# Two mixture-of-experts stages: the second half's routing and sort issued between the expert units of the first half

## What was changed

The routing and the sort of each engine are cut into small steps (Python generators). `weave` runs one sequence and issues steps of another between its steps, at places given by a list: step i of the side sequence goes ahead of step `at[i]` of the main one. In both mixtures the second half's routing and sort are issued in this way between the expert units of the first half; in the first mixture the norm and the transposes of the second half are issued between the sort steps of the first half. To have PSUM banks for both, the units' transposes use bank 0 alone and their results bank 1 alone (each was alternating between two), routing uses banks 6 and 7, and the sort of the two halves uses banks 4 and 5, and 6 and 7. The buffers of the sort's distances and 0/1 matrices (`ab`, `hot`) grow from 4 to 8 tiles, and ScalarE's copies of sorted rows lag by 3 or 4 pairs of tiles in place of 1. The units' owners and the slots of the gather are worked out before the sort of the first half.

```diff
+def run(steps):
+
+    for _ in steps:
+        pass
+
+
+def weave(main, side, at, until=None):
+
+
+    done = 0
+    for n, _ in enumerate(main):
+        while done < len(at) and at[done] <= n:
+            next(side, None)
+            done += 1
+        if n == until:
+            return
+
+
+def spread(first, steps, count):
+
+    return [first + i * steps // count for i in range(count)]
 
...
@@ -904,9 +929,9 @@
         self.blk = sb("blk", [P, 3, E])
         self.own = sb("own", [P, NBLK, E])
         self.ownf = sb("ownf", [P, NBLK])
-        self.slotf, self.mid = sb("slotf", [P, 4, TH]), sb("mid", [P, 2, TH])
+        self.slotf, self.mid = sb("slotf", [P, 4, TH]), sb("mid", [P, PARTS, 2, TH])
         self.bits = sb("bits", [P, 3, 2, TH], I32)
-        self.ab, self.hot = sb("ab", [P, 4, TS]), sb("hot", [P, 4, TS])
+        self.ab, self.hot = sb("ab", [P, NH, TS]), sb("hot", [P, NH, TS])
 
...
+    def turn_tensor(self, pe, part):
 
         ps, K = self.ps, self.K
         for k in range(4 * part, 4 * part + 4):
             pe.wait_ge(self.normed, k // 2 + 1)
-            if k >= 2:
+            if k % 4 >= 2:
                 pe.wait_ge(self.tr_ev, k - 1)
             for u in range(4):
                 i = 8 * (k % 4) + 2 * u
-                ins = pe.transpose(ps[:, k % 2, u * P:(u + 1) * P],
+                ins = pe.transpose(ps[:, 6 + k % 2, u * P:(u + 1) * P],
                                    self.XN[part][:, i:i + 2].rearrange("p t c -> p (t c)"), K["ident"][:])
...
         for i in range(TH):
-            pe.wait_ge(self.tr_ev, 4 * part + i // 8 + 1)
             half = slice(i % 2 * C, (i % 2 + 1) * C)
-            ins = pe.matmul(ps[:, 2 + i % 2, i // 2 * E:(i // 2 + 1) * E],
+            ins = pe.matmul(ps[:, 6 + i % 2, i // 2 * E:(i // 2 + 1) * E],
                             self.XT[half, i // 8, i // 2 % 4 * P:(i // 2 % 4 + 1) * P], self.gw[half], start=True, stop=True)
-        ins.then_inc(self.lg_mm, 1)
-        between()
-
+            if i == TH - 1:
+                ins.then_inc(self.lg_mm, 1)
+            if i % 8 == 7:
+                yield
+
...
+    def sort_bank(self, t):
+
+        return 4 + 2 * (t // TH) + t // 2 % 2
+
+    def sort_tensor(self, pe, part):
+
+        pe.wait_ge(self.placed, part + 1)
         for t in range(part * TH, (part + 1) * TH):
             pe.wait_ge(self.hot_out, t + 1)
-            if t % 2 == 0 and t >= 4:
+            if t % 2 == 0 and t % TH >= 4:
                 pe.wait_ge(self.xs_out, t // 2 - 1)
             for s in range(SB):
                 c0 = t % 2 * SB * C + s * C
-                ins = pe.matmul(ps[0:SBT, 4 + t // 2 % 2, c0:c0 + C], self.hot[:, t % 4, s * SBT:(s + 1) * SBT],
+                ins = pe.matmul(self.ps[0:SBT, self.sort_bank(t), c0:c0 + C], self.hot[:, t % NH, s * SBT:(s + 1) * SBT],
                                 self.XN[part][:, t % TH], start=True, stop=True)
             ins.then_inc(self.sorted, 1)
-        pe.wait_ge(self.xs_out, (part + 1) * TH // 2)
+            if t % TH == TH - 1 and part == 0:
+                pe.wait_ge(self.xs_out, TH // 2)
+            yield
 
...
@@ -1046,11 +1086,11 @@
 
         def turn(n):
 
-            if n >= 2:
-                pe.wait_ge(self.xc_out, n - 1)
+            if n >= 1:
+                pe.wait_ge(self.xc_out, n)
             pe.wait_ge(self.x_in[n % 4], 16 * (n // 4 + 1))
             for s in range(2):
-                ins = pe.transpose(ps[:, n % 2, s * P:(s + 1) * P], self.xb[:, n % 4, s * P:(s + 1) * P], K["ident"][:])
+                ins = pe.transpose(ps[:, 0, s * P:(s + 1) * P], self.xb[:, n % 4, s * P:(s + 1) * P], K["ident"][:])
             ins.then_inc(self.turned, 1)
...
@@ -1071,13 +1111,13 @@
 
         def down(n, found):
 
-            if n >= 2:
-                pe.wait_ge(self.y_out, n - 1)
+            if n >= 1:
+                pe.wait_ge(self.y_out, n)
             pe.wait_ge(self.prod, n + 1)
             for b in range(UNIT):
                 for half in range(2):
                     c0 = (2 * b + half) * C
-                    ins = pe.matmul(ps[:, 6 + n % 2, c0:c0 + C], self.hid[:, n % 2, b, half],
+                    ins = pe.matmul(ps[:, 1, c0:c0 + C], self.hid[:, n % 2, b, half],
                                     self.WR[:, bass.ds(found[b], 1), 2 * HID:WC], start=True, stop=True)
...
+            act.copy(self.XT[:, k % 4], self.ps[:, 6 + k % 2, :]).then_inc(self.tr_ev, 1)
+            yield
+
+    def exp_scalar(self, act, part):
+
         act.wait_ge(self.exp_in, part + 1)
         act.activation(self.mx[:, part, 3], self.mx[:, part, 2], ACT.Exp).then_inc(self.exp_out, 1)
+        yield
+
+    def sort_scalar(self, act, part, lag):
 
         def rows(pair):
             act.wait_ge(self.sorted, 2 * pair + 2)
             for t in (2 * pair, 2 * pair + 1):
                 if t >= NX:
                     act.wait_ge(self.scattered[t % NX], 16 * (t // NX))
-            act.copy(self.xs[:, 2 * pair % NX:2 * pair % NX + 2].rearrange("p t c -> p (t c)"), ps[0:SBT, 4 + pair % 2, :]
-                     ).then_inc(self.xs_out, 1)
+            act.copy(self.xs[:, 2 * pair % NX:2 * pair % NX + 2].rearrange("p t c -> p (t c)"),
+                     self.ps[0:SBT, self.sort_bank(2 * pair), :]).then_inc(self.xs_out, 1)
         act.wait_ge(self.chosen, part + 1)
         for t in range(part * TH, (part + 1) * TH):
-            if t >= 4:
-                act.wait_ge(self.hot_out, t - 3)
-            act.activation(self.ab[:, t % 4], self.K["slots"][:], ACT.Abs, bias=self.mid[:, 0, t % TH:t % TH + 1]
+            if t >= NH:
+                act.wait_ge(self.hot_out, t - NH + 1)
+            act.activation(self.ab[:, t % NH], self.K["slots"][:], ACT.Abs, bias=self.mid[:, part, 0, t % TH:t % TH + 1]
                            ).then_inc(self.apart, 1)
-            if t % 2 and t % TH > 2:
-                rows(t // 2 - 1)
-        rows((part + 1) * TH // 2 - 1)
+            if t % 2 and t % TH > 2 * lag:
+                rows(t // 2 - lag)
+            yield
+        for pair in range((part + 1) * TH // 2 - lag, (part + 1) * TH // 2):
+            rows(pair)
+            yield
...
@@ -1129,7 +1186,7 @@
             act.wait_ge(self.turned, n + 1)
             if n >= 2:
                 act.wait_ge(self.up, n - 1)
-            act.copy(self.xc[:, n % 2].rearrange("p s n -> p (s n)"), ps[:, n % 2, 0:2 * P]).then_inc(self.xc_out, 1)
+            act.copy(self.xc[:, n % 2].rearrange("p s n -> p (s n)"), ps[:, 0, 0:2 * P]).then_inc(self.xc_out, 1)
...
+    def sort_vector(self, dve, part):
+
+        for t in range(part * TH, (part + 1) * TH):
+            dve.wait_ge(self.apart, t + 1)
+            if t >= NH:
+                dve.wait_ge(self.sorted, t - NH + 1)
+            dve.tensor_scalar(self.hot[:, t % NH], self.ab[:, t % NH], self.mid[:, part, 1, t % TH:t % TH + 1], None,
+                              ALU.is_equal).then_inc(self.hot_out, 1)
+            yield
...
             if n >= 4:
                 dve.wait_ge(self.stored[n % 4], 16 * (n // 4))
-            dve.tensor_copy(self.yb[:, n % 4], ps[:, 6 + n % 2, 0:SB * C]).then_inc(self.y_out, 1)
+            dve.tensor_copy(self.yb[:, n % 4], ps[:, 1, 0:SB * C]).then_inc(self.y_out, 1)
...
@@ -1332,25 +1450,64 @@
 
             @block.tensor
             def _(pe):
-                for part in range(first, PARTS):
-                    mix.route_tensor(pe, part)
+                if first:
+                    side = chain(mix.turn_tensor(pe, 1), mix.rank_tensor(pe, 1), mix.sort_tensor(pe, 1))
+                    at = [6, 6, 7, 7, 9, 9, 10, 10] + [14] + spread(19, 6, TH)
+                else:
+                    run(mix.turn_tensor(pe, 0))
+                    run(mix.rank_tensor(pe, 0))
+                    weave(mix.sort_tensor(pe, 0), mix.turn_tensor(pe, 1), [19, 20, 21, 22, 27, 28, 29, 30])
+                    side = chain(mix.rank_tensor(pe, 1), mix.sort_tensor(pe, 1))
+                    at = [5] + spread(14, 11, TH)
                 pe.wait_ge(*weights_in)
-                mix.tensor(pe)
+                units = mix.tensor(pe)
+                weave(units, side, at, NU - 3)
+                run(side)
+                run(units)
 
             @block.scalar
             def _(act):
-                for part in range(first, PARTS):
-                    mix.route_scalar(act, part)
+                if first:
+                    side = chain(mix.norm_scalar(act, 1), mix.turn_scalar(act, 1), mix.exp_scalar(act, 1),
+                                 mix.sort_scalar(act, 1, 4))
+                    at = [2, 2, 4, 4] + [6, 7, 7, 8] + [14] + spread(17, 6, TH) + [23, 24, 24, 24]
+                else:
+                    run(mix.norm_scalar(act, 0))
+                    run(mix.turn_scalar(act, 0))
+                    run(mix.exp_scalar(act, 0))
+                    weave(mix.sort_scalar(act, 0, 3), chain(mix.norm_scalar(act, 1), mix.turn_scalar(act, 1)),
```

(108 more changed lines are left out.)

35 lines of the change are left out of this document (22 added, 13 removed).

## What the kernel has to compute

```python
def _ffn_ref(x, gate_w, gate_b, w1, w2, w3):          # used twice, with its own weights
    logits = jnp.einsum('bsd,de->bse', x, gate_w) + gate_b
    probs = jax.nn.softmax(logits, axis=-1)
    top_probs, top_idx = jax.lax.top_k(probs, 2)
    top_probs = top_probs / jnp.sum(top_probs, axis=-1, keepdims=True)
    dispatch = jnp.sum(jax.nn.one_hot(top_idx, n_experts, dtype=x.dtype) * top_probs[..., None], axis=-2)
    h1 = jnp.einsum('bsd,edh->bseh', x, w1)
    h2 = jnp.einsum('bsd,edh->bseh', x, w2)
    hidden = jax.nn.silu(h1) * h2
    expert_out = jnp.einsum('bseh,eho->bseo', hidden, w3)
    return jnp.einsum('bseo,bse->bso', expert_out, dispatch)
...
    x = _L0_conv_ref(x, L0_conv_W, L0_conv_b)
    x = x + _L1_conv_ref(_gn(x), ...)
    t = _to_tokens(x)
    t = t + _L2_attn_ref(_ln_t(t), ...)
    t = t + _L2_ffn_ref(_ln_t(t), ...)      # first mixture
    t = t + _L3_attn_ref(_ln_t(t), ...)
    t = t + _L3_ffn_ref(_ln_t(t), ...)      # second mixture
    return _from_tokens(t, x)
```

## The kernel as it stood

| | us |
| --- | --- |
| median of 3 runs | 1202.17 (1201.46 to 1218.06) |
| profiled execution, its own time | 1209.59 |
| its span in the profile | 1207.7 |
| PE (TensorE matmul) busy | 734.2 (61%) |
| DVE (VectorE) busy | 678.0 (56%) |
| POOL (GpSimd) busy | 464.4 (38%) |
| ACT (ScalarE) busy | 416.5 (34%) |

### Its profile

How to read it: one execution, slowest core, us unless ns; L and a number is a source line. 1 busy time by engine, 2 the same in 40 slices (tenths; PEclk the granted TensorE clock), 3 DMA queues, 4 the chain that set the end, 5 groups by cost and what they waited for, 6 DMA issues and landing times. The chain is left out here.

```text
span 1207.7 us, 16769 instructions
## 1 busy us (share of the span) xinstructions
PE 734.2 (61%) x5373; PEld 578.6 (48%) x5373; DVE 678.0 (56%) x1275; ACT 416.5 (34%) x796; POOL 464.4 (38%) x430
## 2 busy tenths in 40 slices
PE   2988945026436699990498515598517799990100
PEld 2864934016325588880244415533317688880100
DVE  6480673974764455554685795577474455550401
ACT  2452233114314455550243124243305455550100
POOL 0340332305605600676676004700006500775775
PEclk9979967556556599995598556599656599995555
DMA  3001910001201233441611001200001233441211
GB/s 111 6 0 33 294 24 0 1 1 37 60 5 34 56 111 113 134 133 36 108 26 24 1 0 30 55 1 1 18 1 43 59 108 114 135 128 29 68 34 37
DMA packets 82902, 66.69 MB, mean 55 GB/s; under 512 B 28181, under 2 KB 75749, under 8 KB 82819
## 3 DMA queue, kind: packets, MB, share of 16 engines
q1 hardware_dynamic: 60904, 46.73, 13.8%
q0 software_dynamic: 20480, 18.49, 6.4%
q10 hardware_dynamic: 1435, 0.40, 0.2%
HBM read 32.17 MB, written 33.29 MB: 54 GB/s over the span
## 5 line engine op out<-in xcount | busy, mean ns | idle before, releaser
L974 POOL DMA_INDIRECT blocks_x<-L_ffnmxs,L_ffnplace x96 | 111.2, 1159 | 255.0 <-ACT L_ffnmxs L1113 179.3
L985 POOL DMA_INDIRECT L_ffngy<-blocks_y,L_ffnslot x128 | 122.8, 959 | 178.8 <-DMA blocks_y<-L_ffnyb 140.4
L985 POOL DMA_INDIRECT gy_last<-blocks_y,L_ffnslot x128 | 126.8, 990 | 55.1 <-issue 38.4
L1022 PE MATMUL L_ffnps<-L_ffnmxm,L_ffnmhot 128*76 128x64 f32 x768 | 92.2, 301 | 77.3 <-DVE L_ffnmhot L1235 76.7
L1067 PE MATMUL L_ffnps<-L_ffnxc,L_ffnwr 64*128 64x128 f32 x1728 | 130.4, 292 | 4.7 <-DVE L_ffnwr L1041 4.7
L1269 DVE TENSOR_TENSOR L_ffnhid<-L_ffngate,L_ffnps 128x512 f32<-128x512 f32 x108 | 74.3, 688 | 103.3 <-ACT L_ffngate L1139 103.3
L1022 PEld LDWEIGHTS L_ffnps<-L_ffnmxm,L_ffnmhot 128*76 128x76 f32 x768 | 84.8, 210 | 86.2 <-DVE L_ffnmhot L1235 85.9
L1080 PE MATMUL L_ffnps<-WR,L_ffnhid 128*128 x864 | 121.1, 284 | 1.2 <-DVE L_ffnhid L1269 1.2
L1067 PEld LDWEIGHTS L_ffnps<-L_ffnxc,L_ffnwr 64*128 64x128 f32 x1728 | 109.3, 194 | 23.7 <-issue 23.6
L1080 PEld LDWEIGHTS L_ffnps<-WR,L_ffnhid 128*128 128x128 f32 x864 | 106.2, 193 | 14.6 <-issue 2.1
L1235 DVE TENSOR_SCALAR L_ffnmhot<-L_ffnmab,L_ffnmmid 128x304 f32<-128x304 f32 x96 | 40.1, 426 | 73.5 <-ACT L_ffnmab L1119 64.9
(11 more groups left out here) (341 smaller groups left out, 1504.0 us busy)
## 6 DMA issues: line engine op xcount, KB each, us to landing
L_ffnxb<-blocks_x SPq DMA_DIRECT2D x108, 128.0 KB
blocks_y<-L_ffnyb SPq DMA_DIRECT2D x108, 128.0 KB, 2.6
blocks_x<-zeros SPq DMA_DIRECT2D x2, 3456.0 KB, 20.2
WR<-in_L_ffn_w SPq DMA_DIRECT2D x10, 512.0 KB, 10.6
Xc<-in_x SPq DMA_DIRECT2D x4, 512.0 KB, 7.6
L_ffngy<-blocks_y,L_ffnslot POOLq DMA_INDIRECT x128, 2.4
gy_last<-blocks_y,L_ffnslot POOLq DMA_INDIRECT x128, 2.4
out_x<-o_y SPq DMA_DIRECT2D x8, 256.0 KB, 2.1
```

The lines of the kernel that those rows point to most:

```text
L974: pool.indirect_dma_start(self.XD[part], bass.IndirectOffsetOnAxis(self.place[0:SBT, part, i:i + 1], 0), self.xs[:, t % NX], None).then_in ...
L985: pool.indirect_dma_start(self.GY[part][:, k, t], None, self.YD[part], bass.IndirectOffsetOnAxis(self.slot[:, part, k, t:t + 1], 0)).then_ ...
L1022: ins = pe.matmul(ps[0:SBT, 4 + t // 2 % 2, c0:c0 + C], self.hot[:, t % 4, s * SBT:(s + 1) * SBT], self.XN[part][:, t % TH], start=True, s ...
```

## A guess before measuring

GpSimd's queue was taken to set each mixture stage's end, so earlier first-half gathers shorten it: 42 us gained in the first mixture, 36 us in the second; 1202 - 78 = 1124 us, predicted as 1125 us, range 1090 to 1165 us.

## On the chip

Change in run time: +0.89%.

The changed kernel takes 1215.8 us (median of 14 runs, 1209.1 to 1220.5) against 1202.4 us for the kernel before (14 runs). The ratio is 1.0089, 95% interval 1.0056 to 1.0122: about 0.9% slower, outside the predicted range of 1090 to 1165 us and slower where faster was forecast. The ratio is taken over executions in the faster of two states that a kernel's executions can fall into, so it is not quite the quotient of the medians. The profiled execution has a span of 1214.7 us (its own time 1216.5 us), 7.0 us more than before; the profiled execution of the kernel before was itself 7 us above its median.

A forecast was written before the change was run, and what follows sets the result against it.

The forecast's parts named there:

- The end follows GpSimd's queue: End of each mixture stage: each microsecond by which first-half results come earlier comes off, until second-half units become the later.
- The second half's units stay shorter than a gather: Second half's units, both mixtures: at 62 to 68 us they stay shorter than a gather (487.9 to about 570 us).
- The single PSUM banks: Units' transposes and results: single banks add a wait on copies that today end before the next matmul; nothing counted.
- The way to a loss: Woven halves: in-order queues stall units on routing waits and single banks, 170 us each, about 1242 us; slower over 2%: 0.04.
- a chance of 0.06: Whole kernel: the chance given to a time within 2% of the kernel before; faster by over 2% had 0.9.
- the engines' sums: First mixture's woven half: engines need at least DVE 82 us, PE 106 us, or about 90 at the higher clock.
- the first 13 units with choosing: First mixture, ahead of the second half's sort and scatter: 13 units with choosing and placing take about 50 us.
- the second mixture's scatter start 25 us later: Second mixture: scatter starts 25 us later than 911, behind VectorE's work on 18 units, and ends near 983.
- The last units: First mixture, behind the second half's scatter: the last units, which wait for it, take an estimated 10 us.
- some 7 us later: First mixture: the woven stretch of about 106 us starts some 7 us later than 330.
- 46 was assumed: Second half's sort and scatter, first mixture: 46 us; GpSimd's 32 scatter transfers were named as a second limit.
- the 446: First mixture: the first half's gather starts near 446 us instead of 488, 42 us gained.

## Looking back

### Why the prediction was wrong

**The main cause.** The units issued between the routing steps delayed the second half's scatter by as much as they saved behind it. From the end of the first half's scatter to the start of the second half's, the first mixture took 79.3 us instead of 45.6; from the end of the linear stage to the scatter, the second took 113.4 us instead of 54.7. In return the wait from the scatter's end to the gather fell by 52.8 and 54.7 us. With a scatter that ended 13.5 us later for the first half of the first mixture and one 10.6 us longer for its second half, the gathers that set the end started 5.0 and 7.8 us later, and the kernel took 1215.8 us instead of 1202.4. With the routing issued ahead of the units as before and only the sort woven, the kernel took 1195.3 us, about 20 us less; with VectorE's last five routing steps (the slots of the gather) also spread over five units in place of one, it took 1180.1 us (ratio to the kernel before 0.9802). So the weaving of the routing is the part that loses and that of the sort the part that gains, though the sort alone gained little (0.9944, interval 0.9899 to 0.9988) until those steps were spread.

**What was right.** The end follows GpSimd's queue: the first half's gather was 7.8 us late in the second mixture, the last gather 7.6 us, and the profiled span is 7.0 us longer. The second half's units stay shorter than a gather. The single PSUM banks, for which the prediction counted nothing, cost next to nothing: in the changed kernel TensorE stands idle for 2.8 us ahead of the matmuls that wait for the results' bank and for 1.2 us ahead of the transposes that wait for theirs, in all over both mixtures. The way to a loss that the prediction named, in-order queues that stretch each woven half to 170 us, came close to what happened: from the end of the first half's scatter to the gather it was 152.1 us (160.6 before), from the end of the linear stage 175.5 us (172.0 before). So neither woven half became much shorter, for the reason named there in part, queues stalled in order; the single banks, its other part, had hardly a share. The prediction left a chance of 0.06 for a time within 2% of the kernel before, where this one lies.

**The step that failed: the engines' sums taken as the time of the woven stretch.** The prediction added up each engine's busy time, took the largest sum, 106 us or about 90, as what a woven half needs at least, gave the first 13 units with choosing (the two best experts) and placing (the rows' targets in the scatter) 50 us, and let the second mixture's scatter start 25 us later for VectorE's work on 18 units. The first stretch took 79.3 us to the scatter, and the second scatter started 63.1 us later. The routing is one chain on VectorE, each step waiting for the one before it: 27.7 us from choosing to placing with no unit between, 52.7 us with eleven units between. Eight of these stand between two steps and take about 1.9 us each from the chain (0.29, 0.68 and 0.42 us of work, partly overlapping, and a stop of 0.77 us ahead of the weight copy), about 15 us by this estimate. The other three stand between the end of choosing and the start of placing, which was issued behind unit 6: 10.0 us in place of 1.3. With the weight copies moved to ScalarE the chain took 43.0 us, with the units almost empty 39.2 us (part of the computation left out), while half the matmuls left out saved only 1.7 us. So between choosing and placing the units' share of VectorE and the chain add up instead of overlapping, and TensorE does not pace them; of the 11.5 us that were left with the units almost empty, 7.2 lie at that one place between choosing and placing.

The chain is not the whole delay. Of the 33.7 us that the first mixture lost ahead of the scatter, 25.0 lie between choosing and placing and 8.9 between placing and the first transfer (4.1 us before, 13.0 after), where VectorE's owner steps and the first sort steps stand between units. In the second mixture 37.5 us lie ahead of choosing, 14.1 in the chain and 7.1 behind it.

**The second failure: steps tied to unit numbers.** In the second mixture choosing is issued behind unit 11, and each unit makes a round trip through TensorE, ScalarE and VectorE: choosing began 60.3 us behind the linear stage instead of 22.8, and 23.6 with the routing issued ahead of the units. With the units almost empty it still began 51.9 us behind it. That points to the order, more than the work, as what holds the chain up here; how much of it is the clock and how much the round trip was not taken apart.

**The clock, left out of the units' share.** The prediction's two values for TensorE, 106 us and about 90 "if the higher clock of the unit stretch is granted to the routing too", both leave the units at the clock that they had before (0.94 and 1.00 in the unit stretches). In the woven stretches the granted clock was 0.56 and 0.64 of full speed, and at the lower level a unit took 4.3 us of TensorE instead of 2.35. Behind both waits for the scattered blocks (11.7 and 14.4 us) and behind seven pauses of TensorE for VectorE's weight copies (1.57 to 5.72 us) it went to 0.50 or was still there. The price shows where TensorE does pace: with the sort woven alone and VectorE's five slot steps together behind one unit, a pause of 2.62 us in the first mixture was followed by 51 us at a clock of 0.51, and with these steps placed behind five different units the clock stayed at 1.00 over the same units and the kernel took 15 us less. That price was not fixed: in the same run the same steps brought a pause of 2.63 us in the second mixture, and the clock was low for only about 6 us behind it. The Trainium skill, page "TensorE: Matmul & The Clock Gate", section "HAM oscillation — how this bites in real kernels", says that waits between bursts of matmuls put TensorE back to the lower clock and that it pays for the return each time. The falls after these two pauses agree with it, though the waits in the page's example are longer.

**Sizes that were off.** The last units were given 10 us behind the scatter and took 16.5 and 16.4, at half clock. The second half's work in the first mixture was expected to start some 7 us later, and the first half's scatter, which it follows, ended 13.5 us later. That scatter was no slower (47.7 us, 47.5 before) but started 13.4 us later (293.2 us instead of 279.8): VectorE's owner and slot steps (7.0 us) stand ahead of its first 0/1 matrix, and the second half's norm steps between the first matrices. The scatter of the second half took 56.3 us in the first mixture, where 46 was assumed. One sum does not close either: 330, 7 and 106 us make 443, not the 446 at which the prediction let the first gather start; and how two halves of 170 us make the 1242 us of its way to a loss is not shown there.

**What stays open.** Of the second mixture's 37.5 us ahead of the choosing, 8.4 went with the units' work; the rest was put down to order because it did not go, and no run moved the choosing to another unit with everything else kept. Nor was the changed kernel run with its slot steps spread and the routing still woven, so the 15 us of the spreading are known only with the routing ahead of the units.

### What to carry to other kernels

Before weaving two stages, find the engine on which the first one is a chain of dependent steps and count what the second puts on that engine, queue stops included: there the two added up here, whatever the other engines had free, and a step tied to a unit's number waited for that unit even when the unit did almost nothing. In this kernel it paid to weave what waits for a slow outside party (a sort held back by a scatter of 46 us) and to leave the chain of dependent steps whole. And place the woven steps so that TensorE does not stop for long: one stop of 2.62 us was followed by 51 us at half clock.

### What the runs showed of the hardware

How long TensorE stayed at the lower clock under the work of the units differed widely, for the same stream of matmuls. It rose within 3 to 4 us of the first unit's matmuls in the kernel before (first mixture, 417.4 to about 421 us), with the routing ahead of the units and the slot steps together (365.7 to 369 and 911.6 to 915 us) and with the slot steps spread (second mixture, 896.9 to 900 us). It took about 14 us in the second mixture of the kernel before (953 to 967 us), 20 us with the slot steps spread (first mixture, 365 to 385 us) and 32 us in the changed kernel behind the wait for the scattered blocks (481 to 513 us), though TensorE worked all the time. With the slot steps together behind unit 12 it was busy for 50.6 of 51 us at a clock of 0.51 before the clock rose again, and behind the same pause in the second mixture about 6 us. The page "TensorE: Matmul & The Clock Gate" of the Trainium skill, section "What you observe", has the clock rise early in sustained matmul work. The first four of these stretches agree with that, the longer ones do not, and what decides here was not found.

Nor did every pause bring the clock down. With the slot steps spread it stayed at 1.00 through a pause of 1.57 us (to 402.9 us), and in the changed kernel it went to 0.50 about a microsecond behind a pause of 1.28 us (to 383.1 us).
